# Attention with a relative-position bias: moving x, key/value and null transposes to another PSUM bank, and the products with v behind the scores

## The chip, the cores and the metric

The kernel runs on one core of a Trainium2 chip. The metric is device time in microseconds (us) of one execution; lower is better. A core has TensorE (PE; its weight loads are listed as PEld), VectorE (DVE), ScalarE (ACT), GpSimd (POOL) and SyncE (SP), each with its own queue of instructions that it works through in order. They meet at semaphores.

## What is computed

The kernel adds to x (16 x 512 x 512) one attention layer: layer norm, 16 query heads of 64, one key/value head shared by all heads, normalised queries and keys, a bias by relative position, a null key and value taken from `cond_64`, a causal mask, and an output product with layer norm.

```python
xn = ln(x, g_norm)
q = (xn @ Wq).reshape(b, n, HEADS, DIM_HEAD).transpose(0, 2, 1, 3)
kv = xn @ Wkv
k, v = (kv[..., :DIM_HEAD], kv[..., DIM_HEAD:])
k = jnp.concatenate([nk, k], axis=1)      # null key and value in front
v = jnp.concatenate([nv, v], axis=1)
q, k = l2norm(q) * q_scale, l2norm(k) * k_scale
sim = jnp.einsum('bhid,bjd->bhij', q, k) * SCALE + attn_bias
sim = jnp.where(causal, neg, sim)
attn = jax.nn.softmax(sim, axis=-1)
out = jnp.einsum('bhij,bjd->bhid', attn, v)
out = out.transpose(0, 2, 1, 3).reshape(b, n, HEADS * DIM_HEAD)
return x + ln(out @ Wout, g_out)
```

## The kernel before, in words

The rows of x are worked through in 64 tiles of 128 rows: 16 batch entries, which this text calls batches, of four tiles each. Tile j of a batch attends to j + 1 blocks of 128 keys, so its four tiles have one, two, three and four key blocks. Every engine runs the same outer loop over tiles and 16 head steps per tile, and in each step it issues what the hand-written constants name for that step. Work on one tile is spread over several: in step h of tile t, scores of head h of tile t are made, while q, key and value of tile t + 1 are made, transposed probabilities of head h - 8 are made (so steps 0 to 7 finish the heads 8 to 15 of tile t - 1), and the output product of tile t - 1 runs.

TensorE, in the order of a step: transposes of the probabilities of head h - 8 (L386, one per key block, into one of two banks by the parity of the head); the pieces of other tiles; if h is 0 or 8, the products with v of a group of eight heads (L401); and the scores of head h (L419, L420, into a ring of three banks). The pieces are x transposes (L325), the key/value product (12 matmuls of 144 columns), the q products in two halves of four chunks each, the transpose of the null probabilities (L330), of the key (L351), four groups of q transposes (L361), and eight chunks of the output product with one null product (L376). A chunk is three matmuls of 512 columns, since values are kept as a high and a low half (`three`, L312 to L314).

PSUM has eight banks: three for scores, two for transposed probabilities, `o_bank` for the products with v, `m0` and `m1` for the pieces. Before the change, x transposes, key/value, q half 0 and the output product share `m1`; null transpose, q half 1, key and q transposes share `m0`. Whatever is written to a bank is copied out by ScalarE (the high half) and VectorE (the low half, `lo_half`, L221) before the bank is written again.

ScalarE per step: copy of an even head's transposed probabilities (L469), copies of pieces (x L474, null L479, key/value L483, q and its squares L491 and L493, transposed q L499), copy of the product with v (L505), exponential of head h (L525). VectorE: low halves (L221), copy of an odd head's transposed probabilities (L639), sums of squares (L643), keys (L656, L665), statistics and normalisation of x (L671 to L679), statistics of the output and z (L684 to L691), scores plus bias with their minimum (L701), sums of the softmax (L715, L717), and y (L725). GpSimd: reciprocal roots, null probabilities (L763), the scaling of probabilities (L767, four heads at every fourth step) and normalised q (`q_norm`, L777). SyncE loads x and the mask and stores y; the load of a later x waits until y of the tile that used its buffer is done.

Of the kernel before, what the change touches and what calls it, by code (L numbers as in the profile page):

```python
# [22 lines left out]
def cond_attention_kernel(nc, x, cond, mask, g_norm, wq, wkv, q_scale, k_scale, null_bias,  # L23
                          w0, b0, g0, w1, b1, g1, w2, b2, wout, g_out, table_dram, out):
    f32, f32r, u8 = mybir.dt.float32, mybir.dt.float32r, mybir.dt.uint8
    ALU = mybir.AluOpType
# [39 lines left out]
    with ctx:  # L66
# [209 lines left out]
        def _(pe):  # L276
# [39 lines left out]
            def piece(b, j, h):  # L316
# [4 lines left out]
                if h == X_AT and up:  # L321
                    need(pe, x_norm_done, U + 1)
                    need(pe, z_done, U - 2)
                    for c in range(DC):
                        last = nc.tensor.transpose(m1[:, c * P:(c + 1) * P], x_norm[:, c * P:(c + 1) * P], ident[:])  # L325
                    last.then_inc(xT_made, 1)
                if h == NULL_AT and down:
                    need(pe, null_p_done, 4 * O + 4)
                    need(pe, qTl_ready, min(4 * U, 4 * TILES))
                    nc.tensor.transpose(m0[0:96, 0:P], null_p[:, oj % 2].rearrange("p a h -> p (a h)"), ident[:]).then_inc(null_pT_made, 1)  # L330
                if h == KV_AT and up:
                    need(pe, xTl_ready, U + 1)
                    for c in range(DC):
                        last = three(m1[:, 0:KVN], xT_h[:, c, :], xT_l[:, c, :], wk_h[:, c, :], wk_l[:, c, :], c == 0, c == DC - 1)
                    last.then_inc(kv_made, 1)
                for half, bank in ((0, m1), (1, m0)):
                    for c in range(DC):
                        if h == Q_AT[half][c] and up:
                            if c == 0 and half:
                                need(pe, qTl_ready, 4 * U)  # L340
                                need(pe, null_pT_ready, U - 1)
                            elif c == 0:
                                need(pe, kv_copied, U + 1)
                            cols = slice(half * HALF, (half + 1) * HALF)
                            last = three(bank[:], xT_h[:, c, :], xT_l[:, c, :], wq_h[:, c, cols], wq_l[:, c, cols], c == 0, c == DC - 1)
                            if c == DC - 1:
                                last.then_inc(q_made[half], 1)
                if h == KT_AT and up:
# [14 lines left out]
                for p in range(PAIRS):  # L363
                    if h == OUT_AT[p] and down:
                        if p == 0 and up:
                            need(pe, norm2_done[0], U + 1)
                        elif p == 0:
                            need(pe, null_pT_ready, O + 1)
                        if p % 4 == 0:
                            need(pe, oTl_ready, 2 * O + p // 4 + 1)  # L370
                        last = three(m1[:], oT_h[:, p, :], oT_l[:, p, :], wo_h[:, p, :], wo_l[:, p, :], p == 0, False)
                        if p % 4 == 3:
                            last.then_inc(oT_used, 1)
                        if p == PAIRS - 1:
                            need(pe, null_pT_ready, O + 1)
                            nc.tensor.matmul(m1[:], null_pT[:], null_w[:], start=False, stop=True).then_inc(out_made, 1)  # L376

            def step(b, j, h):
# [10 lines left out]


                bb, jj, hh, there = head_at(b, j, h, LAG_V)
                if there and hh % GROUP == GROUP - 1:
                    T, g = tile_of(bb, jj), hh // GROUP
                    need(pe, pT_even, T * PAIRS + 4 * g + 4)
                    need(pe, pT_odd, T * PAIRS + 4 * g + 4)
                    if g == 0:
                        need(pe, v_copied, T + 1)
                    need(pe, oTl_ready, 2 * T + g)
                    for k in range(jj + 1):
                        for i in range(2):  # L400
                            last = nc.tensor.matmul(o_bank[i * DH:(i + 1) * DH, :], v[:, k, :],  # L401
                                                    probs[:, TR + i:TR + PR:2, k * P:(k + 1) * P],
                                                    start=(k == 0), stop=(k == jj))
                    last.then_inc(pv_made, 1)

                if real(b, j):
# [13 lines left out]
                    nc.tensor.matmul(bank[:, 0:n], q_l1[:, h, :], hm, start=False, stop=True).then_inc(scores_made, 1)  # L420

# [4 lines left out]
        def _(act):  # L426
# [35 lines left out]
            def step(b, j, h):  # L462
# [9 lines left out]
                if up and h == X_AT:  # L472
                    need(act, xT_made, U + 1)
                    nc.scalar.activation(xT_h[:].rearrange("p c n -> p (c n)"), m1[:], ACT.Copy).then_inc(xTh_ready, 1)  # L474
                if real(b, j, -1) and h == NULL_AT:
# [3 lines left out]
                    nc.scalar.activation(null_pT[:], m0[0:96, 0:P], ACT.Copy).then_inc(null_pT_hi, 1)  # L479
                if up and h == KV_AT:  # L480
                    need(act, kv_made, U + 1)
                    need(act, v_copied, U - 1)
                    nc.scalar.activation(kv[:, uj % 2, :], m1[:, 0:KVN], ACT.Copy).then_inc(kv_copied, 1)  # L483
                    need(act, kv_copied, U + 1)
                    nc.scalar.activation(k_squares[:], kv[:, uj % 2, 0:DH], ACT.Square,
                                         accum_out=norm2[:, uj % 2, H:H + 1]).then_inc(k_sq, 1)
                for half, bank in ((0, m1), (1, m0)):
                    if up and h == Q_DONE[half]:
# [11 lines left out]
                ob, oj, hh, there = head_at(b, j, h, LAG_V)  # L500
                if there and hh % GROUP == GROUP - 1:
                    O, g = tile_of(ob, oj), hh // GROUP
                    need(act, pv_made, 2 * O + g + 1)
                    need(act, oT_used, 2 * (O - 1) + g + 1)
                    nc.scalar.activation(oT_h[:, 4 * g:4 * g + 4, :].rearrange("p c n -> p (c n)"), o_bank[:], ACT.Copy).then_inc(oTh_ready, 1)  # L505
# [16 lines left out]
                if there:  # L522
# [4 lines left out]
                    if e % QUAD == QUAD - 1:  # L527
                        q = slice(e - QUAD + 1, e + 1)
                        need(act, null_d_done, T * QUAD + e // QUAD + 1)
                        nc.scalar.activation(null_e[:, ej % 2, q], null_d[:, ej % 2, q], ACT.Exp).then_inc(null_e_done, 1)  # L530

# [4 lines left out]
        def _(dve):  # L536
# [73 lines left out]
            def step(b, j, h):  # L610
                up, (ub, uj) = real(b, j, 1), where(b, j, 1)
                U = tile_of(ub, uj)
                if real(b, j, -1) and h == NULL_AT + 1:
                    ob, oj = where(b, j, -1)
                    need(dve, null_pT_hi, tile_of(ob, oj) + 1)
                    lo_half(nc.vector, null_pT[32:64, :], m0[32:64, 0:P], null_pT[32:64, :]).then_inc(null_pT_ready, 1)
                if up and h == X_AT + 1:
                    need(dve, xTh_ready, U + 1)
# [213 lines left out]
```

## Time and profile before

| | |
|---|---|
| time, median of 3 runs | 2176.81 us (2176.75 to 2177.94) |
| the profiled execution: time | 2176.93 us |
| the profiled execution: span, first to last instruction | 2175.1 us |
| TensorE busy | 1999.5 us, 92% |
| VectorE busy | 1681.6 us, 77% |
| ScalarE busy | 1299.6 us, 60% |
| GpSimd busy | 1288.2 us, 59% |
| DMA queue with the most | 46.07 MB, 6.7% of 16 engines' span |

The busy shares are averages over set-up and the tiles. Matmuls overlap, so a share near 100% does not say that TensorE does all it can. Times in the rows below count from the span's start. The step numbers and head numbers in the text follow the loops; the profile has lines and tiles.

### The profile page before, as it was taken

What the parts mean: (1) busy time and instruction counts of PE and PEld (TensorE: products, weight loads), DVE (VectorE), ACT (ScalarE), POOL (GpSimd) and SP (SyncE); (2) the same over time, 40 slices, a digit from 0 to 9 for tenths busy, and PEclk for the clock granted to TensorE, in tenths of its full rate; (3) what the DMA queues carried; (4) which work ended last, traced back from release to release, by engine and by line L of the source; (5) the groups of instructions that cost most, each with busy time, mean ns of one, the idle gap of its engine ahead of it and who ended that gap; (6) DMA issues with size and microseconds to landing.
All of it is one profiled execution on the core that took longest, in us unless ns stands there. A gap on an engine that the chain in (4) does not pass through costs nothing.

```text
span 2175.1 us, 38994 instructions
## 1 busy us (share of the span) xinstructions
PE 1999.5 (92%) x11288; PEld 1492.8 (69%) x11288; DVE 1681.6 (77%) x5007; ACT 1299.6 (60%) x3965; POOL 1288.2 (59%) x1550
## 2 busy tenths in 40 slices
PE   4589999999999999999999999999999999999997
PEld 1377777777677677777767767777777777776775
DVE  6577787887778787787877778788777878877775
ACT  3266565666666566665666666566666656666664
POOL 0166566566566666566665656666565655665663
PEclk9689999999999999999999999999999999999999
DMA  4200000000000000000000000000000000000000
GB/s 138 94 1 22 20 11 21 21 12 21 21 13 18 22 20 12 20 22 11 20 22 14 18 20 17 15 21 12 20 22 21 11 22 21 12 20 22 11 16 15
DMA packets 28400, 48.56 MB, mean 22 GB/s; under 512 B 4368, under 2 KB 6928, under 8 KB 28192
## 3 DMA queue, kind: packets, MB, share of 16 engines
q1 hardware_dynamic: 28192, 46.07, 6.7%
q8 instruction: 96, 1.57, 0.3%
q14 instruction: 112, 0.92, 0.1%
HBM read 29.24 MB, written 16.82 MB: 21 GB/s over the span
## 4 chain that ended last, share of the span: by engine, by line
PE 53%; issue 15%; POOL 13%; DVE 12%; ACT 4%; DMA 2%; SPq 1%; DVEq 0%; ACTq 0%; POOLq 0%
PE bank L312 9%; PE bank L401 9%; PE bank L313 8%; PE bank L314 8%; POOL probs L767 8%; PE bank L386 6%; DVE probs L701 4%; PE bank L419 4%; PE bank L420 4%; PE bank L361 2%; DVE probs L639 2%; POOL rnorm L756 2%; DMA x_in<-in_x 1%; POOL q_norm L777 1%; ACT probs L525 1%
## 5 line engine op out<-in xcount | busy, mean ns | idle before, releaser
L525 ACT ACTIVATE probs<-probs,neg_max 128x512 f32<-128x512 f32 (+3 forms) x1024 | 575.3, 562 | 597.8 <-DVE neg_max L701 594.3
L701 DVE CUSTOM_DVE_ANT_0 probs<-bank,bias,neg_null_s 128x512 f32<-128x512 f32 (+3 forms) x1024 | 559.1, 546 | 317.8 <-PE bank L420 277.7
L767 POOL TENSOR_TENSOR probs<-probs,rden 128x1024 f32<-128x1024 f32 (+3 forms) x512 | 634.5, 1260 | 0.0
L386 PE MATMUL bank<-ident,probs 128*128 128x128 f32 x2560 | 455.6, 276 | 63.0 <-ACT probs L469 49.0
L386 PEld LDWEIGHTS bank<-ident,probs 128*128 128x128 f32 x2560 | 316.0, 141 | 135.3 <-POOL probs L767 51.5
L763 POOL TENSOR_TENSOR null_p<-null_e,rden 128x12 f32<-128x12 f32 x256 | 53.6, 209 | 592.9 <-DVE rden L717 592.9
L469 ACT ACTIVATE probs<-bank 128x512 f32<-128x512 f32 (+3 forms) x512 | 215.0, 420 | 159.0 <-PE bank L401 154.4
L401 PE MATMUL bank<-probs,v 128*64 128x512 f32 x1280 | 303.8, 604 | 1.4 <-issue 1.4
L419 PE MATMUL bank<-k_hl,q_hh 128*128 128x256 f32 (+2 forms) x768 | 293.6, 383 | 0.0
L756 POOL TENSOR_TENSOR rnorm<-norm2c,neg_half 128x8 f32<-128x8 f32 x128 | 210.9, 1648 | 110.4 <-DVE norm2c L647 108.7
L777 POOL TENSOR_TENSOR q_norm<-q_raw,rnorm 128x512 f32<-128x512 f32 x256 | 266.3, 1040 | 0.1
L312 PE MATMUL bank<-wq_h,xT_h 128*128 128x512 f32 x512 | 227.2, 444 | 37.6 <-ACT kv L483 24.4
L420 PE MATMUL bank<-k_hm,q_l 128*128 128x256 f32 (+2 forms) x768 | 259.8, 338 | 0.0
L639 DVE COPY probs<-bank 128x512 f32<-128x512 f32 (+3 forms) x512 | 245.9, 480 | 3.3 <-PE bank L386 1.0
L312 PE MATMUL bank<-wo_h,oT_h 128*128 128x512 f32 x512 | 228.5, 446 | 0.0
L221 DVE TENSOR_TENSOR q_l<-bank,q_hh 64x512 fp32r<-64x512 f32 x256 | 174.0, 680 | 60.5 <-ACT q_hh L499 60.4
L419 PEld LDWEIGHTS bank<-k_hl,q_hh 128*128 128x128 f32 x768 | 145.6, 190 | 94.8 <-issue 78.7
L313 PE MATMUL bank<-wq_l,xT_h 128*128 128x512 f32 x512 | 204.7, 400 | 0.0
L314 PE MATMUL bank<-wq_h,xT_l 128*128 128x512 f32 x512 | 203.8, 398 | 0.0
L314 PE MATMUL bank<-wo_h,oT_l 128*128 128x512 f32 x512 | 201.3, 393 | 0.0
L313 PE MATMUL bank<-wo_l,oT_h 128*128 128x512 f32 x512 | 201.1, 393 | 0.0
L525 ACT ACTIVATION_READ_ACCUMULATOR probs<-probs,neg_max 128x1 f32 x1024 | 192.7, 188 | 0.0
(128 smaller groups left out, 3587.1 us busy)
## 6 DMA issues: line engine op xcount, KB each, us to landing
x_in<-in_x SPq DMA_DIRECT2D x64, 256.0 KB, 2.9
out<-y SPq DMA_DIRECT2D x64, 256.0 KB, 3.2
bias<-bias_table SPq DMA_DIRECT2D x4, 1024.0 KB, 11.0
probs<-in_L_cond_Wq SPq DMA_DIRECT2D x1, 2048.0 KB, 13.3
probs<-in_L_cond_Wout SPq DMA_DIRECT2D x1, 2048.0 KB, 14.9
bias<-in_L_cond_w SPq DMA_DIRECT2D x1, 1024.0 KB, 8.8
mask_u<-in_mask_BxS_bf SPq DMA_DIRECT2D x16, 64.0 KB, 3.2
bias<-in_L_cond_b SPq DMA_DIRECT2D x2, 256.0 KB, 6.2
```

The source lines that it names most:

```text
L312: nc.tensor.matmul(dst, a_h, b_h, start=first, stop=False)
L313: nc.tensor.matmul(dst, a_h, b_l, start=False, stop=False)
L314: return nc.tensor.matmul(dst, a_l, b_h, start=False, stop=last)
L386: last = nc.tensor.transpose(pT_bank[hh % 2][:, k * P:(k + 1) * P], probs[:, s % TR, k * P:(k + 1) * P], ident[:])
L401: last = nc.tensor.matmul(o_bank[i * DH:(i + 1) * DH, :], v[:, k, :], probs[:, TR + i:TR + PR:2, k * P:(k + 1) * P], start=(k == 0), stop= ...
L419: nc.tensor.matmul(bank[:, 0:n], q_hh[:, h, :], hl, start=True, stop=False)
L420: nc.tensor.matmul(bank[:, 0:n], q_l1[:, h, :], hm, start=False, stop=True).then_inc(scores_made, 1)
L525: nc.scalar.activation(probs[:, (T * H + e) % TR, 0:n], probs[:, (T * H + e) % TR, 0:n], ACT.Exp, bias=neg_max[:, ej % 2, e:e + 1], scale= ...
L639: nc.vector.tensor_copy(probs[:, TR + hh % PR, 0:n], pT_bank[1][:, 0:n]).then_inc(pT_odd, 1)
L701: nc.vector.tensor_tensor_reduce(out=probs[:, (T * H + h) % TR, 0:n], in0=score_bank[(j * H + h) % SR][:, 0:n], in1=bias[:, h, 0:n][:, ::- ...
L767: nc.gpsimd.tensor_tensor(probs[:, at:at + 2, 0:n], probs[:, at:at + 2, 0:n], rden[:, qj % 2, lo:lo + 2].unsqueeze(2).to_broadcast([P, 2, ...
L777: nc.gpsimd.tensor_tensor(q_norm[:, slot, :, :], heads.unsqueeze(2).to_broadcast([P, 4, 2, DH]), rnorm[:, vj % 2, 4 * i:4 * i + 4].unsquee ...
```

## The change

The step constants are new. x transposes and key/value move from the tile after the present one (steps 1 and 4, in `m1`) to the tile after that (steps 11 and 14, in `o_bank`). The null transpose moves from step 6 in `m0` to step 4 in `o_bank`. Q half 0 moves from steps 5 and 6 to 1 and 2, half 1 from 8 and 9 to 5 to 7, with their copies on ScalarE (6 and 9 to 3 and 7) and sums on VectorE (7 and 10 to 5 and 8). The output chunks move from 9 to 14 to 6 to 13, statistics and z of the output from 15 to 14, y from step 3 to step 2 of the next tile, the q transposes from 13, 15, 2 and 4 to 12, 15, 1 and 2. Within a step, TensorE issues the output chunks ahead of the transposes, and the products with v behind the scores; ScalarE copies the product with v behind the exponential; GpSimd makes `q_norm` ahead of the scaling. The waits follow the banks: the products with v wait for the null transpose or the key/value copy of the tile that came through `o_bank` before them, and x transposes for the low half of the last product.

```diff
-    X_AT, KV_AT, NULL_AT, KT_AT = 1, 4, 6, 11
-    Q_AT = ((5, 5, 6, 6), (8, 8, 8, 9))
-    Q_DONE = (6, 9)
-    OUT_AT, OUT_DONE = (9, 10, 10, 11, 12, 12, 13, 14), 14
-    FINISH_AT, Z_AT, Y_AT = 15, 15, 19
-
-    NORM_AT, NORM_TILE = (10, 11, 14, 2), (1, 1, 1, 0)
-    QT_AT, QT_TILE = (13, 15, 2, 4), (1, 1, 0, 0)
-    STATS_AT, X_NORM_AT = 6, 8
+    STATS_AT, X_NORM_AT, X_AT, KV_AT = 6, 10, 11, 14
+    Q_AT = ((1, 1, 2, 2), (5, 5, 6, 7))
+    Q_COPY_AT, Q_SUM_AT = (3, 7), (5, 8)
+    NULL_AT, KNORM_AT, KT_AT = 4, 7, 10
+    OUT_AT, OUT_DONE = (6, 7, 9, 9, 10, 11, 12, 13), 13
+    FINISH_AT, Z_AT, Y_AT = 14, 14, 18
+
+    NORM_AT, NORM_TILE = (7, 7, 12, 0), (1, 1, 1, 0)
+    QT_AT, QT_TILE = (12, 15, 1, 2), (1, 1, 0, 0)
...
-                if h == X_AT and up:
-                    need(pe, x_norm_done, U + 1)
-                    need(pe, z_done, U - 2)
...
+                nxt, L = real(b, j, 2), tile_of(*where(b, j, 2))
+                if h == X_AT and nxt:
+                    need(pe, x_norm_done, L + 1)
+                    need(pe, oTl_ready, 2 * (L - 2))
+                    for c in range(DC):
+                        last = nc.tensor.transpose(o_bank[:, c * P:(c + 1) * P], x_norm[:, c * P:(c + 1) * P], ident[:])
+                    last.then_inc(xT_made, 1)
+                if h == NULL_AT and down:
+                    need(pe, null_p_done, 4 * O + 4)
+                    need(pe, oTl_ready, 2 * O + 1)
+                    nc.tensor.transpose(o_bank[0:96, 0:P], null_p[:, oj % 2].rearrange("p a h -> p (a h)"), ident[:]).then_inc(null_pT_made, 1)
+                if h == KV_AT and nxt:
+                    need(pe, xTl_ready, L + 1)
...
                             elif c == 0:
-                                need(pe, kv_copied, U + 1)
+                                need(pe, xTl_ready, U + 1)
+                                need(pe, z_done, U - 2)
...
                     nc.tensor.matmul(bank[:, 0:n], q_l1[:, h, :], hm, start=False, stop=True).then_inc(scores_made, 1)
+
+                bb, jj, hh, there = head_at(b, j, h, LAG_V)
+                if there and hh % GROUP == GROUP - 1:
+                    T, g = tile_of(bb, jj), hh // GROUP
+                    need(pe, pT_even, T * PAIRS + 4 * g + 4)
+                    need(pe, pT_odd, T * PAIRS + 4 * g + 4)
...
+                    need(pe, oTl_ready, 2 * T + g)
+                    if g:
+                        need(pe, null_pT_ready, T + 1)
+                    elif real(bb, jj, 2):
+                        need(pe, kv_copied, T + 3)
```

The loops that move within a step (the output chunks on TensorE, the copy of the product with v on ScalarE, `q_norm` on GpSimd) are the same lines as before in another place, and not shown.

## Rows read from the trace of the kernel before

**Rows 1.** Windows: one tile of two key blocks, then one batch (engines' busy us).

```profile
core 0: us, PE busy (x) PEld busy (x) DVE busy (x) ACT busy (x) POOL busy (x), PEclk, DMA share, GB/s
1158.17:1185.43 27.26, 25.14 (x150) 19.91 (x150) 22.97 (x77) 17.80 (x62) 17.15 (x25) 1.00 0.06 21
...
1158.17:1286.50 128.33, 121.76 (x703) 91.67 (x702) 101.78 (x309) 79.66 (x247) 80.42 (x97) 1.00 0.05 18
```

**Rows 2.** TensorE's waits, 300 to 2100 us (total us, times, longest).

```profile
PE bank L386 <- ACT probs L469: 42.0, 70, 0.9
PE bank L312 <- ACT kv L483: 21.9, 41, 0.7
PE bank L312 <- DVE null_pT L221: 10.1, 30, 0.6
PE bank L386 <- POOL probs L767: 6.7, 14, 0.5
```

**Rows 3.** Timeline of TensorE, three key blocks (start, us, engine, line, idle).

```profile
1190.75 0.33 PE L420 MATMUL bank<-k_hm,q_l 128*128 128x384 f32 x1
1191.87 0.41 PE L386 MATMUL bank<-ident,probs 128*128 128x128 f32 x2 [0.79 <-ACT probs L469]
...
1200.66 0.39 PE L313 MATMUL bank<-wq_l,xT_h 128*128 128x512 f32 x1
1200.90 0.39 PE L314 MATMUL bank<-wq_h,xT_l 128*128 128x512 f32 x1
```

**Rows 4.** The waits of all engines over the span.

```profile
DVE probs L701 <- PE bank L420: 277.7, 346, 4.0
```

**Rows 5.** Timeline of VectorE, around the start of a tile of two key blocks.

```profile
1157.99 0.69 DVE L684 BATCH_NORM_STATS2 o_st<-bank 128x6 f32<-128x512 f32 x1
...
1159.66 0.34 DVE L701 CUSTOM_DVE_ANT_0 probs<-bank,bias,neg_null_s 128x128 f32<-128x128 f32 x1
...
1163.98 0.68 DVE L221 TENSOR_TENSOR q_l<-bank,q_hh 64x512 fp32r<-64x512 f32 x1 [0.31 <-ACT q_hh L499]
1164.59 0.27 DVE L639 COPY probs<-bank 128x128 f32<-128x128 f32 x1
1164.79 0.47 DVE L701 CUSTOM_DVE_ANT_0 probs<-bank,bias,neg_null_s 128x256 f32<-128x256 f32 x1
...
1165.37 0.75 DVE L725 SCALAR_TENSOR_TENSOR y<-y,o_rs,x_in 128x512 f32<-128x512 f32 x1
1166.04 0.48 DVE L701 CUSTOM_DVE_ANT_0 probs<-bank,bias,neg_null_s 128x256 f32<-128x256 f32 x1
```

**Rows 6.** Timeline of TensorE: light steps, two and four key blocks.

```profile
1169.98 0.27 PE L386 MATMUL bank<-ident,probs 128*128 128x128 f32 x1
...
1170.33 0.38 PE L386 MATMUL bank<-ident,probs 128*128 128x128 f32 x2
...
1233.34 0.49 PE L386 MATMUL bank<-ident,probs 128*128 128x128 f32 x3
...
1234.13 0.60 PE L386 MATMUL bank<-ident,probs 128*128 128x128 f32 x4
```

**Rows 7.** Timeline of VectorE, four key blocks.

```profile
1222.74 0.55 DVE L639 COPY probs<-bank 128x384 f32<-128x384 f32 x1
1223.20 0.74 DVE L701 CUSTOM_DVE_ANT_0 probs<-bank,bias,neg_null_s 128x512 f32<-128x512 f32 x1
...
1223.87 0.69 DVE L221 TENSOR_TENSOR xT_l<-bank,xT_h 128x512 fp32r<-128x512 f32 x1
```

**Rows 8.** Timeline of VectorE: low half of the key, mask, and what follows.

```profile
1180.62 0.29 DVE L221 TENSOR_TENSOR k_hl<-bank,k_hm 64x128 fp32r<-64x128 f32 x1
...
1181.94 0.48 DVE L701 CUSTOM_DVE_ANT_0 probs<-bank,bias,neg_null_s 128x256 f32<-128x256 f32 x1
```

**Rows 9.** Timeline of ScalarE behind a product with v, two key blocks.

```profile
1174.59 0.38 ACT L469 ACTIVATE probs<-bank 128x256 f32<-128x256 f32 x1 [1.30 <-PE bank L401]
1174.87 0.59 ACT L505 ACTIVATE oT_h<-bank 128x512 fp32r<-128x512 f32 x1
1175.48 0.51 ACT L525 ACTIVATE probs<-probs,neg_max 128x256 f32<-128x256 f32 x1
```

More of the change, by code:

```diff
@@ L347, in piece @@
                                 last.then_inc(q_made[half], 1)
+                for p in range(PAIRS):
+                    if h == OUT_AT[p] and down:
+                        if p == 0 and up:
+                            need(pe, norm2_done[0], U + 1)
+                        elif p == 0:
+                            need(pe, null_pT_ready, O + 1)
+                        if p % 4 == 0:
+                            need(pe, oTl_ready, 2 * O + p // 4 + 1)
+                        last = three(m1[:], oT_h[:, p, :], oT_l[:, p, :], wo_h[:, p, :], wo_l[:, p, :], p == 0, False)
+                        if p % 4 == 3:
+                            last.then_inc(oT_used, 1)
+                        if p == PAIRS - 1:
+                            need(pe, null_pT_ready, O + 1)
+                            nc.tensor.matmul(m1[:], null_pT[:], null_w[:], start=False, stop=True).then_inc(out_made, 1)
+                nxt, L = real(b, j, 2), tile_of(*where(b, j, 2))
[11 more added lines that the diff above has]
+                    need(pe, xTl_ready, L + 1)
+                    for c in range(DC):
+                        last = three(o_bank[:, 0:KVN], xT_h[:, c, :], xT_l[:, c, :], wk_h[:, c, :], wk_l[:, c, :], c == 0, c == DC - 1)
+                    last.then_inc(kv_made, 1)
                 if h == KT_AT and up:
@@ L362, in piece @@
                         last.then_inc(qT_made, 1)
[L363 to L376, printed above, removed]
             def step(b, j, h):
@@ L388, in step @@
                 piece(b, j, h)
[L391 to L404, printed above, removed]
                 if real(b, j):
@@ L640, in step @@
                 for half, bank in ((0, m1), (1, m0)):
-                    if up and h == Q_DONE[half] + 1:
+                    if up and h == Q_SUM_AT[half]:
                         need(dve, q_sq[half], U + 1)
@@ L752, in step @@
                 for half in range(2):
-                    if up and h == Q_DONE[half] + 2:
+                    if up and h == Q_SUM_AT[half] + 1:
                         part = slice(half * 8, half * 8 + 8)
@@ L756, in step @@
                         nc.gpsimd.tensor_tensor(rnorm[:, uj % 2, part], norm2c[:, uj % 2, part], neg_half[:, 0:8], ALU.pow).then_inc(rnorm_done, 1)
+                for i in range(4):
+                    if h == NORM_AT[i] and real(b, j, NORM_TILE[i]):
+                        vb, vj = where(b, j, NORM_TILE[i])
+                        V = tile_of(vb, vj)
+                        need(pool, rnorm_done, 2 * V + i // 2 + 1)
+                        need(pool, qT_made, 4 * V + i - 1)
+                        slot = slice(4 * (i % 2), 4 * (i % 2) + 4)
+                        heads = q_raw[:, 4 * i * DH:4 * (i + 1) * DH].rearrange("p (a d) -> p a d", d=DH)
+                        nc.gpsimd.tensor_tensor(q_norm[:, slot, :, :], heads.unsqueeze(2).to_broadcast([P, 4, 2, DH]),
+                                                rnorm[:, vj % 2, 4 * i:4 * i + 4].unsqueeze(2).unsqueeze(3).to_broadcast([P, 4, 2, DH]),
+                                                ALU.mult).then_inc(q_norm_done, 1)
                 qb, qj, qh, there = head_at(b, j, h, 1)
@@ L768, in step @@
                                                 rden[:, qj % 2, lo:lo + 2].unsqueeze(2).to_broadcast([P, 2, n]), ALU.mult).then_inc(scaled, 1)
[L769 to L780 removed]
+                if up and h == 1:
                     need(pool, k_norm2c_done, U + 1)
```

87 lines of the change are left out of this document (36 added, 51 removed).

## Prediction

> **What bounds the kernel.** I read the windows of one batch of four tiles in the steady part first: 128.33 us, TensorE busy 121.76 of them (95%) at a granted clock of 1.00, the 2.4 GHz level. In the tile of two key blocks, where VectorE has most to do beside TensorE's work, it is busy 22.97 of 27.26 us [rows 1]. So TensorE sets the pace, VectorE stands close behind in that tile, and only TensorE's waits can be won. Then I read TensorE's own waits over 1800 us, 14 batches [rows 2]. The reader is to see four kinds: transposes of probabilities held up by ScalarE's copy of an earlier one, q products by the copy of key/value out of their bank, q products by VectorE's half of the null transpose, transposes by GpSimd's scaling.
>
> The listed idle time understates a wait. A matmul of 512 columns is drawn 0.39 us long, but the next starts 0.24 us after it; the 0.79 us gap of a transpose stands in an interval of 1.12 us from start to start [rows 3]. Each listed wait so hides some 0.16 us. The four kinds sum to 80.7 us idle in 155 waits [rows 2]; with 155 x 0.16 = 25 us that is 106 us, 7.5 per batch. That is the lower end. The batch shown has 128.33 - 121.76 = 6.6 us idle [rows 1]; with 155 / 14 = 11 waits that hide 0.16 it loses 8.4, and if 20 shorter ones (which leave no gap) lose 0.16 each, 12: the upper end. I take 10.3 us per batch as what waiting costs now, a little above the middle because the short ones surely exist. In 16 batches that is 165 us, the most that any reordering can give.
>
> **The change, part by part.** No instruction of TensorE, VectorE, ScalarE or GpSimd is added or removed; all of it is order.
>
> *Waits removed.* x, key/value and null transposes leave the two q banks. Q half 0 no longer has the key/value copy in front of it, nor Q half 1 the null transpose: the second and third kind, 21.9 + 10.1 us idle [rows 2], go. Twelve q matmuls now stand in steps 1 and 2 (12 x 0.24 = 2.9 us), where TensorE had little and ran into the two banks of transposes: I count most of the first kind as gone with them. With the scores in front of the products with v, VectorE gets heads 0 and 8 before TensorE turns to a product; it had waited for scores up to 4.0 us at a time [rows 4]. So the reciprocals, and GpSimd's scaling behind them, start earlier. That covers q_norm in front of the scaling, which I cost at nothing: the scaling of heads 12 and 13 is needed at step 4, behind a product with v and four q chunks. If that cover is gone, the transposes wait for GpSimd as now, by the 6.7 us of [rows 2] or more. SP's queue holds the x load behind y, which is finished a step earlier: a gain or nothing.
>
> *New wait 1, step 5.* The transpose of head 13 needs VectorE's copy of head 11 (step 3) out of the same bank. In VectorE's queue that copy now stands behind the low half of the last q transpose (from step 5 to 3), that behind y (from 3 to 2), and that behind the scores of head 2, which TensorE issues after two q chunks and a q transpose. VectorE idles until these scores and then has in a row: scores, y, low half, copy. TensorE meanwhile has three scores and two sets of transposes, for steps 3 and 4 are light. For two key blocks VectorE's pitches are: scores with a small subtraction 0.58, without it about 0.41, y 0.67, low half 0.61, copy of one block 0.20 [rows 5]; with 0.1 for a hand-off, 1.99 us. A light step of TensorE is 1170.33 - 1169.98 = 0.35 us [rows 6]; two, and the null transpose, make 0.75. Wait: 1.24. For four key blocks the scores take 0.67 and the copy of three blocks 0.46 [rows 7], so 2.51 against two light steps of 0.79 [rows 6], 1.63 with the null transpose: 0.88. The other two tiles I estimate at 1.0 each. Sum 4.1 us per batch, 3 to 5: all of these operations stand in the trace.
>
> *New wait 2, step 0.* The products with v of heads 0 to 7 need VectorE's copy of head 7 (step 15). The statistics of the output and z now stand ahead of it, in step 14: 1159.66 - 1157.99 = 1.67 us [rows 5]. Before, they stood behind that copy. It is felt if VectorE comes late. For two key blocks I add VectorE's queue from the low half of the second product to that copy: six scores 2.46, four copies of 0.35 (between those of one and three blocks) 1.4, statistics and z 1.67, three low halves 1.83, key copy and mask 1181.94 - 1180.62 = 1.32 [rows 8], x normalised and the small ones an estimated 1.0 (from y's 0.67 and the subtraction's 0.17): 9.7 us. TensorE's steps 9 to 15 and 0 hold six output chunks and the null product 4.5, eight sets of transposes (0.11 per block: four are drawn 0.60, three 0.49 [rows 6]) and eight scores 3.8, x, key and q transposes and key/value, 25 at the same 0.11, 2.75: 11.05 us. VectorE starts its queue some 1.75 us after the product ends, because ScalarE's copy of the product, 0.59 us, now stands behind the exponential, 0.51, and that behind the copy of a transpose, 0.28, that waits for the product [rows 9]; the rest is hand-offs. 9.7 + 1.75 - 11.05 = 0.4. With none of VectorE's own waits for ScalarE counted it could be 0 in the tiles with more room, with them up to 1.1. I take 0.6 per tile, 2.4 per batch (0 to 4.4).
>
> *New wait 3, and the rest.* That later copy of the product also holds output chunk 4, moved from step 12 to 10. Transpose copy, exponential, copy, low half are 0.28 + 0.51 + 0.59 + 0.61 [rows 5, 9], with hand-offs 2.2 us, against 2.1 us of TensorE (two chunks, a score, two sets of transposes; more with more blocks): 0 to 0.4, taken 0.15 per tile, 0.6 per batch. The last q transpose, now one step behind the one before it (two before), waits for a low half: 0 to 0.3 per tile, 0.25 per batch taken. For hand-offs priced at nothing I add 0.2 per tile, 0.8 per batch.
>
> Waits after: 4.1 + 2.4 + 0.6 + 0.25 + 0.8 = 8.15 us per batch against 10.3. The gain is 2.15 us, times 16 = 34 us. The profiled execution took 2176.93 us (span 2175.1), the median is 2176.81, so nothing is to correct between them: 2176.9 - 34 = 2142.5, and I say 2142.
>
> What a shared bank costs, the trace shows: the q products waited 41 times, 21.9 us, for key/value to be copied out of theirs [rows 2]. The Trainium skill, Perfetto Trace Analysis, section Optimizing Tensor Performance, says that independent groups of matmuls should rotate through different banks, so that emptying one overlaps the next group. The trace agrees with it there. By that rule this change only moves the trouble, since x, key/value and null transposes now share the bank of the products with v. By my sum the copies fit between.
>
> **The rivals.** *Shared bank.* Key/value is made in step 14, and the product with v at step 0 waits for its copy. Between them TensorE has a q transpose, two sets of probability transposes and two scores, some 1.5 us. ScalarE has an exponential, a transpose copy and key/value's own, about 1.1 us. For: ScalarE is late whenever VectorE is. Against: the copy of head 7 comes later still. At the old price, 21.9 us idle and 41 x 0.16 in 14 batches, it is 2 us per batch, and the gain is gone: 2175.
>
> *Slower.* New wait 2 is large because VectorE comes late to step 14. At its full 1.67 us per tile in place of 0.6 the waits are 8.15 + 4.3 = 12.4 per batch, 34 us slower than before; half way, 10.3, nothing. I put this case at 2195. It decides from 0.6 + 2.15/4 = 1.14 us per tile. For: VectorE's 22.97 of 27.26 us [rows 1]. Against: that is the fullest tile; one and four blocks leave more room.
>
> *Faster still.* VectorE keeps up, since heads 0 and 8 reach it earlier, and only new wait 1 is left: 10.3 - 4.1 = 6.2 us per batch, 99 us: 2078.
>
> **Numbers.** Forecast 0.55, faster still 0.13, shared bank 0.10, slower 0.22. The forecast's own range, by the bounds of its waits, is 2108 to 2170. For 8 in 10 it reaches to the other cases: 2092 to 2190. Under 0.2% (4 us) a change can't be told from none here. Faster 0.68, same 0.10, slower 0.22.
>
> **What would show it.** In TensorE's waits the kinds for key/value and null_pT are gone. A new one names transposes and VectorE's copy (step 5, about 1 us a tile), another the products with v and that copy. VectorE's idle time in front of scores falls. If the transposes of step 5 do not wait, I have VectorE's order wrong and the time is nearer 2078. If the products with v wait over 1.14 us a tile, or for key/value's copy, it is not faster. A granted clock under 1.00 in the steady part would make all of it wrong.

## The result, and the profile after

The changed kernel takes 2162.45 us (median of 4 runs, 2160.87 to 2162.51) against 2176.78 for the kernel before (4 runs): a ratio of 0.9932, 95% interval 0.9915 to 0.9949, so 14.3 us or 0.7% less. The forecast was 2142, 34 us less, with a range of 2092 to 2190: sign and range were right, and the gain is less than half of the one worked out. The profiled execution of the changed kernel has a span of 2160.7 us.

The windows of one tile of two key blocks and of its batch, in the columns of [rows 1]:

```profile
1148.50:1175.74 27.24, 24.30 (x146) 19.24 (x146) 22.28 (x78) 17.85 (x60) 17.41 (x24) 1.00 0.07 20
1148.50:1276.10 127.60, 120.00 (x702) 90.67 (x702) 100.48 (x309) 80.48 (x247) 80.57 (x97) 1.00 0.06 18
```

The batch is 0.73 us shorter than in [rows 1], at the same granted clock of 1.00. One batch is a small sample. From the first scores of a batch to the first scores of the next, the 14 batches from the second on take 128.67 us before and 127.64 after, in the mean: 1.03 us less, 14.4 in all, which is the whole gain. (The first batch is 6.6 us shorter, and what stands before it and behind the last one is longer by as much. Two of the 14 batches before take 129.4 us, with the granted clock at 0.50 for a part of each; without these two the difference is 0.9 per batch.) TensorE's idle time in the batch shown is not smaller: 127.60 - 120.00 = 7.6 us against 6.6. TensorE's waits over 300 to 2100 us, which answer to [rows 2]:

```profile
PE bank L387 <- DVE probs L646: 62.4, 56, 1.3
PE bank L312 <- DVE oT_l L221: 15.4, 26, 1.0
PE bank L404 <- DVE neg_max L708: 14.0, 14, 1.3
PE bank L421 <- issue: 12.0, 28, 0.5
PE bank L387 <- ACT probs L473: 0.4, 1, 0.4
```

All four kinds of [rows 2] are gone, but for one wait of 0.4 us. In their place stand four others: transposes of probabilities behind VectorE's copy (56 times, one per tile: step 5), output chunks behind the low half of the product with v, the first scores of a batch behind VectorE (14 times, one per batch), and products with v (L421; this view names no releaser). For the last kind the timeline shows it (key/value's copy, VectorE's copy of head 7, the product):

```profile
1175.50 0.28 ACT L489 ACTIVATE kv<-bank 128x144 f32<-128x144 f32 x1
...
1176.68 0.42 DVE L646 COPY probs<-bank 128x256 f32<-128x256 f32 x1
...
1177.20 0.65 PE L421 MATMUL bank<-probs,v 128*64 128x512 f32 x2 [0.35 <-issue]
```

The product starts 0.10 us after VectorE's copy has ended (1176.68 + 0.42 = 1177.10). Key/value's copy out of the shared bank had ended 1.42 us before the product. In sum, the trouble has moved from ScalarE and GpSimd to VectorE. VectorE itself, over the whole span, answers to [rows 4]:

```profile
DVE probs L708 <- PE bank L405: 120.0, 181, 1.9
```

It waits for scores 120.0 us in place of 277.7. So it does get heads 0 and 8 earlier, as forecast.

To compare waits that leave no gap I took, from the records of the trace, each interval between the starts of two matmuls of TensorE less the shortest usual one (the 5th percentile) of the same pair, over 14 batches. A short step from a transpose to the first matmul of a chunk or of scores is counted together with the matmul behind it. How that is done moves "all the rest", and with it the sums, by up to 0.5; the rows above it stay. In us per batch:

| | forecast | after | after, without q_norm's hold (run e12_qnorm_after_rden) |
|---|---|---|---|
| transposes of step 5 | 4.1 | 5.2 | 5.2 |
| products with v, step 0 | 2.4 | 1.0 | 0.1 |
| output chunk 4 | 0.6 | 2.1 | 2.2 |
| last q transpose | 0.25 | 0.4 | 0.4 |
| first scores of a batch | none | 1.2 | 1.2 |
| hand-offs | 0.8 | 1.3 (all the rest) | 1.4 |
| sum | 8.15 | 11.2 | 10.5 |

The kernel before comes to 12.0 by the same count (forecast: 10.3), so 0.8 per batch was won by this count, and 1.03 by the length of the batches, where 2.15 was forecast.

### The profile page after: what moved, and what is told of

Its sections match the earlier page's. It is cut to its first block, busy times and chain, and to the rows that moved or that the text cites. A ratio compares the mean times of both kernels' runs of the same rounds, so it can differ in the third digit from the quotient of the medians.

```text
span 2160.7 us, 39058 instructions
## 1 busy us (share of the span) xinstructions
PE 1968.2 (91%) x11288; PEld 1473.2 (68%) x11288; DVE 1651.8 (76%) x5007; ACT 1311.8 (61%) x3965; POOL 1294.8 (60%) x1550
## 4 chain that ended last, share of the span: by engine, by line
PE 67%; DVE 16%; issue 8%; ACT 5%; DMA 1%; SPq 1%; DVEq 0%; ACTq 0%; POOL 0%
PE bank L421 12%; PE bank L387 10%; PE bank L312 9%; PE bank L313 9%; PE bank L314 9%; PE bank L405 5%; PE bank L404 5%; PE bank L376 5%; DVE probs L708 4%; DVE probs L646 2%; DVE q_l L221 2%; DVE norm L650 2%; ACT probs L525 2%; DVE oT_l L221 2%; ACT oT_h L537 1%
## 5 line engine op out<-in xcount | busy, mean ns | idle before, releaser
L387 PE MATMUL bank<-ident,probs 128*128 128x128 f32 x2560 | 460.7, 278 | 74.8 <-DVE probs L646 70.8
L421 PE MATMUL bank<-probs,v 128*64 128x512 f32 x1280 | 302.9, 601 | 14.8 <-issue 14.6
L404 PE MATMUL bank<-k_hl,q_hh 128*128 128x256 f32 (+2 forms) x768 | 301.0, 392 | 0.0
L221 DVE TENSOR_TENSOR oT_l<-bank,oT_h 128x512 fp32r<-128x512 f32 x128 | 88.6, 692 | 245.5 <-ACT oT_h L537 245.5
L763 POOL TENSOR_TENSOR rnorm<-norm2c,neg_half 128x8 f32<-128x8 f32 x128 | 216.8, 1694 | 7.0 <-DVE norm2c L654 5.4
L505 ACT ACTIVATE q_hh<-bank 128x512 fp32r<-128x512 f32 x256 | 151.1, 590 | 71.1 <-PE bank L376 69.4
## 6 DMA issues: line engine op xcount, KB each, us to landing
probs<-in_L_cond_Wq SPq DMA_DIRECT2D x1, 2048.0 KB, 14.4
```

Source lines behind the costliest of these rows:

```text
L387: last = nc.tensor.transpose(pT_bank[hh % 2][:, k * P:(k + 1) * P], probs[:, s % TR, k * P:(k + 1) * P], ident[:])
L404: nc.tensor.matmul(bank[:, 0:n], q_hh[:, h, :], hl, start=True, stop=False)
```

## The experiments

Eleven kernels ran. The times below are medians. Each ratio is to the kernel before, timed beside it.

**First scores of a batch.** In the changed kernel, the timeline around the start of a batch (start, us, engine, line, idle before):

```profile
1243.32 0.68 DVE L646 COPY probs<-bank 128x512 f32<-128x512 f32 x1
1243.92 0.74 DVE L708 CUSTOM_DVE_ANT_0 probs<-bank,bias,neg_null_s 128x512 f32<-128x512 f32 x1
...
1244.81 0.30 PE L404 MATMUL bank<-k_first,q_hh 128*128 128x128 f32 x1 [0.96 <-DVE neg_max L708]
...
1245.15 3.65 PE L421 MATMUL bank<-probs,v 128*64 128x512 f32 x16
```

The ring of three score banks starts anew with each batch, and 64 heads are not a multiple of three: head 0 of a batch takes the bank of the head just before it. TensorE has to wait until VectorE has read that one. The run lets the banks go round over the whole run:

```diff
-                    before = ring_before(j * H + h, SR)
-                    need(pe, biased, b * NT * H + before + 1)
-                    bank = score_bank[(j * H + h) % SR]
+                    need(pe, biased, T * H + h - SR + 1)
+                    bank = score_bank[(T * H + h) % SR]
...
-                    nc.vector.tensor_tensor_reduce(out=probs[:, (T * H + h) % TR, 0:n], in0=score_bank[(j * H + h) % SR][:, 0:n],
+                    nc.vector.tensor_tensor_reduce(out=probs[:, (T * H + h) % TR, 0:n], in0=score_bank[(T * H + h) % SR][:, 0:n],
```

> Against the changed kernel (2162.45 us) the three score banks are taken in turn over the whole run, not anew in each batch; all else is the same. Theory: the 1.2 us that TensorE waits for VectorE once per batch, at the first scores of a batch, is the price of scores in front of the products with v, since that bank was last used by the score just before. The wait should vanish, and the products with v behind it then wait for VectorE's copy of head 7 for some 0.3 us: 0.9 us x 16 = 14 us less, 2148. Rival: TensorE and VectorE are level there anyway, and the wait only moves to the products with v: within 4 us of 2162.

Measured: 2146.88 us, ratio 0.9859 (0.9844 to 0.9874), 15.6 us under the changed kernel. The kind L404 behind neg_max is gone from TensorE's waits. The theory holds. (The wait was 1.2 us per batch, some 20 us in all; the products with v wait 0.2 us per batch more without it.)

**Why that wait is new: the reorder by itself.** The kernel before, with the loop of the products with v moved behind the scores of its step and nothing else:

```diff
                    nc.tensor.matmul(bank[:, 0:n], q_l1[:, h, :], hm, start=False, stop=True).then_inc(scores_made, 1)
+
+                bb, jj, hh, there = head_at(b, j, h, LAG_V)
+                if there and hh % GROUP == GROUP - 1:
...
+                    last.then_inc(pv_made, 1)
```

> The kernel before with one part of the change alone: products with v behind the scores of their head; banks, steps and the orders of the other engines stay. Theory: feeding VectorE ahead of the products is worth by itself about what its undoing cost in the changed kernel, 49 us, less the first scores' wait that comes with it (1.2 us per batch, 19 us): 2178 - 30 = 2148 or lower. Rival: the old waits for the key/value and null copies and the transposes of steps 2 to 4 don't hang on VectorE's start, and the reorder only brings the new wait: 2178 to 2197.

Measured: 2225.03 us, ratio 1.0218 (1.0201 to 1.0235), 47 us slower than before. TensorE's waits of that run, 300 to 2050 us:

```profile
PE bank L386 <- ACT probs L469: 40.2, 66, 0.9
PE bank L404 <- DVE neg_max L701: 27.4, 13, 2.1
PE bank L312 <- ACT kv L483: 24.7, 53, 0.7
```

The old kinds are still there, and the first scores wait 2.1 us at a time. Before, a product with v of 3.65 us stood between the last scores of a batch and the first of the next, and hid that wait (kernel before):

```profile
1254.65 3.65 PE L401 MATMUL bank<-probs,v 128*64 128x512 f32 x16
1258.23 0.33 PE L419 MATMUL bank<-k_first,q_hh 128*128 128x128 f32 x1
```

There is a second loss. Windows of 1 us around a batch start of this run (busy us of PE, PEld, DVE, ACT, POOL, then the granted clock):

```profile
1278.00:1279.00 1.00, 0.00 (x0) 0.00 (x0) 1.00 (x3) 0.00 (x0) 0.56 (x1) 1.00 0.00 0
1279.00:1280.00 1.00, 0.52 (x4) 0.48 (x6) 0.96 (x4) 0.63 (x2) 0.00 (x0) 1.00 0.03 8
1280.00:1281.00 1.00, 1.00 (x6) 0.26 (x6) 0.65 (x5) 0.28 (x3) 0.23 (x2) 0.77 0.00 0
1281.00:1282.00 1.00, 1.00 (x6) 0.39 (x4) 0.00 (x0) 0.00 (x0) 1.00 (x1) 0.50 0.00 0
```

TensorE was idle, and behind that its granted clock falls to 0.50, the 1.2 GHz level, in the product with v. From first scores to first scores, 8 of 14 batches of this run take some 132.5 us and 6 take 130.7; the granted clock fell to 0.50 behind the start of just these 8. So the next run has the reorder and the banks in turn over the whole run, on the kernel before:

> The kernel before with the products with v behind the scores and, in addition, the score banks in turn over the whole run. The reorder alone took 2225.0 us, 48 above the kernel before, and TensorE's first scores of a batch waited there 2.1 us for VectorE's reading of the bank, 13 times in 14 batches. Theory: that wait, opened by the reorder because the scores no longer have the products with v in front of them, is most of the loss: 16 x 2.1 = 34 us come back, 2188 to 2194. Rival: the products with v that now come behind the first scores are the loss (ScalarE's copy of them and the transposes behind it come later), the wait is only moved to the next instruction: 2215 to 2225.

Measured: 2175.11 us, ratio 0.9981 (0.9969 to 0.9992), 50 us under the run before: more than the 34 expected. Its batches take 128.4 us; 14 x (130.7 - 128.4) = 32 for the wait and 8 x 1.8 = 14 for the clock make 46 of the 50. The start of the last batch, not among the 14, has the same wait and the same fall of the clock: 4 more. The first scores come without a wait:

```profile
1253.79 0.60 PE L386 MATMUL bank<-ident,probs 128*128 128x128 f32 x4
1254.15 0.31 PE L403 MATMUL bank<-k_first,q_hh 128*128 128x128 f32 x1
...
1254.49 3.65 PE L416 MATMUL bank<-probs,v 128*64 128x512 f32 x16
```

So the whole loss of the reorder alone comes from this one wait and the lower clock behind it, and without it the reorder is worth next to nothing in the old schedule (0.2%). The banks in turn were not run there without the reorder; TensorE's waits of the kernel before have no first scores behind VectorE that they could win.

**The reorder in the changed kernel.** The changed kernel with the products with v ahead of the scores again:

```diff
+                bb, jj, hh, there = head_at(b, j, h, LAG_V)
+                if there and hh % GROUP == GROUP - 1:
...
                    before = ring_before(j * H + h, SR)
```

> Against the changed kernel the products with v stand in front of the scores of their head again; every other part of the change stays. Theory: the reorder pays by feeding VectorE before TensorE turns to a product (it waited 278 us for scores before, 120 after); without it VectorE starts each half tile later by the product, 0.9 to 3.6 us, and the waits at steps 5 and 10 and for the copy of head 7 grow by more than the 1.2 us per batch that it gives back at the first scores: 2175 to 2200. Rival: the reorder is worth nothing or harms, the first scores' wait being its only effect: 2143.

Measured: 2211.0 us, ratio 1.0153 (1.0136 to 1.017). The reorder is worth 49 us in the new schedule, and the moves without it lose 33 against the kernel before. Waits of TensorE, 300 to 2050 us (L404 is here the product with v):

```profile
PE bank L387 <- DVE probs L645: 59.2, 53, 1.3
PE bank L404 <- issue: 35.9, 67, 0.8
PE bank L312 <- DVE oT_l L221: 23.5, 54, 1.0
```

More than expected, and the direction the theory had. The products with v wait 67 times where the changed kernel has 27 such waits in this stretch, and those that wait start 0.10 us after VectorE's copy, as above. That the scores in front had given VectorE the time for its late copy is the likely reason; no run shows it by itself.

**q_norm ahead of the scaling.** The changed kernel with q_norm behind the scaling again (the `for i in range(4)` loop on GpSimd, moved behind it):

> The changed kernel with q_norm behind GpSimd's scaling again, all else as changed. Theory: GpSimd's order is worth nothing either way, since the scaling is needed four steps later and q_norm one or two: within 4 us of 2162. Rival: q_norm behind up to 3.8 us of scaling comes late for the q transposes of steps 1 and 2: those then wait up to 0.5 us per tile, 2162 + 32 = 2194.

Measured: 2147.29 us, ratio 0.9859 (0.9844 to 0.9874): 15.2 us under the changed kernel, which neither theory had. The trace shows why. A stretch of the changed kernel:

```profile
1172.11 1.04 POOL L772 TENSOR_TENSOR q_norm<-q_raw,rnorm 128x512 f32<-128x512 f32 x1 [1.48 <-PE bank L376]
...
1172.66 0.52 DVE L722 TENSOR_TENSOR den<-sums,null_e 128x4 f32<-128x4 f32 x1
...
1173.21 0.18 DVE L724 RECIPROCAL rden<-den 128x4 f32<-128x4 f32 x1
1173.30 0.65 DVE L221 TENSOR_TENSOR q_l<-bank,q_hh 64x512 fp32r<-64x512 f32 x1
```

VectorE's addition of the sums, four elements a row, takes 0.52 us and ends when GpSimd's q_norm ends (1172.66 + 0.52 = 1173.18, 1172.11 + 1.04 = 1173.15). Over 300 to 2050 us that addition (min, median, max in ns), in the changed kernel and then with q_norm behind the scaling:

```profile
L722 DVE TENSOR_TENSOR den<-sums,null_e x219: 148/158/719, 302.2 to 2044.7; 128x4 f32<-128x4 f32 x110
```

```profile
L722 DVE TENSOR_TENSOR den<-sums,null_e x220: 146/159/165, 306.8 to 2043.3; 128x4 f32<-128x4 f32 x110
```

In the changed kernel 41 of the 219 take more than 0.25 us, and every one of the 41 ends 0.015 to 0.019 us after a q_norm. In step 12 the mean is 0.42 us in the changed kernel and 0.16 with q_norm behind; 64 x 0.26 = 17 us, near the 15.2. The run that tells a held VectorE from a late scaling keeps q_norm ahead of the scaling, but lets it start only when VectorE has the reciprocals:

```diff
                        need(pool, qT_made, 4 * V + i - 1)
+                        qb, qj, qh, there = head_at(b, j, h, 1)
+                        if there and h % QUAD == 0:
+                            need(pool, rden_done, tile_of(qb, qj) * 4 + qh // QUAD + 1)
```

> The changed kernel with one wait more: in a step where GpSimd has both q_norm and a scaling, q_norm stays ahead of the scaling but does not start before VectorE has the reciprocals of that scaling. So VectorE's addition of the sums (4 elements a row) can no longer fall together with q_norm, while the scaling starts no earlier than in the changed kernel. Theory 1, VectorE's addition is held until GpSimd's q_norm ends, and that made VectorE late: the time is near that with q_norm behind the scaling, 2147 to 2152 us, and the addition takes 0.16 us at step 12 in place of 0.42. Theory 2, what q_norm ahead of the scaling costs is the scaling's delay: the time is as in the changed kernel or above, 2162 to 2170, though the addition is short.

Measured: 2147.04 us, ratio 0.9855 (0.9839 to 0.9871), the same as with q_norm behind the scaling. The timeline:

```profile
1170.01 0.15 DVE L722 TENSOR_TENSOR den<-sums,null_e 128x4 f32<-128x4 f32 x1
1170.19 0.18 DVE L724 RECIPROCAL rden<-den 128x4 f32<-128x4 f32 x1
1170.54 1.04 POOL L775 TENSOR_TENSOR q_norm<-q_raw,rnorm 128x512 f32<-128x512 f32 x1 [2.38 <-DVE rden L724]
...
1171.71 2.04 POOL L788 TENSOR_TENSOR probs<-probs,rden 128x512 f32<-128x512 f32 x2
```

The scaling still stands behind q_norm and the 15 us are won: what costs is the addition that is held. In both runs TensorE's waits have no products with v any more.

**y, the chain of step 5.** The timeline of the changed kernel, tile of two key blocks:

```profile
1155.01 0.36 PE L404 MATMUL bank<-k_hl,q_hh 128*128 128x256 f32 x1
...
1155.53 0.48 DVE L708 CUSTOM_DVE_ANT_0 probs<-bank,bias,neg_null_s 128x256 f32<-128x256 f32 x1 [1.05 <-PE bank L405]
...
1155.93 0.74 DVE L732 SCALAR_TENSOR_TENSOR y<-y,o_rs,x_in 128x512 f32<-128x512 f32 x1
...
1156.60 0.67 DVE L221 TENSOR_TENSOR q_l<-bank,q_hh 64x512 fp32r<-64x512 f32 x1
...
1157.20 0.27 DVE L646 COPY probs<-bank 128x128 f32<-128x128 f32 x1
...
1157.62 0.30 PE L387 MATMUL bank<-ident,probs 128*128 128x128 f32 x1 [1.33 <-DVE probs L646]
```

It is the chain that the forecast named, link by link: in [rows 5] the copy stood ahead of the next scores and y behind them, and no low half between. Taking y out of it:

```diff
-    FINISH_AT, Z_AT, Y_AT = 14, 14, 18
+    FINISH_AT, Z_AT, Y_AT = 14, 14, 16
```

> Against the changed kernel y moves from step 2 to the end of step 0, where VectorE is idle. Theory: the wait at step 5 (1.1 to 1.5 us per tile) is VectorE's row of score, y, low half and copy; without y's 0.67 us it falls by about 0.6 to 0.65 per tile, as ScalarE's copy then comes just in time: 64 x 0.6 = 38 us less, 2124. Rival: ScalarE's copy of the last q transpose is what is late, y only fills the gap: under 10 us less, the wait of step 5 as long as before. A second rival: the time saved at step 5 comes back at output chunk 4 and the products with v, about half, 2143.

Measured: 2134.28 us, ratio 0.9801 (0.9786 to 0.9815), 28 us under the changed kernel, between the two expectations. In TensorE's waits, 300 to 2050 us, the transposes fall from 59.9 us, 54 times, to this, while output chunk 4 rises from 14.4:

```profile
PE bank L387 <- DVE probs L646: 27.5, 55, 0.7
PE bank L312 <- DVE oT_l L221: 22.3, 28, 1.2
```

That is 32.4 us less and 7.9 more in 13.7 batches, so 38 less and 9 more in 16: 29, near the 28 measured. The theory's gain came in full, and a part of it went back to output chunk 4, as the second rival had it.

**ScalarE's copy of the product.** In [rows 9] the copy of the product came ahead of the exponential. In the changed kernel:

```profile
1165.83 0.51 ACT L525 ACTIVATE probs<-probs,neg_max 128x256 f32<-128x256 f32 x1 [0.53 <-DVE neg_max L708]
1166.34 0.58 ACT L537 ACTIVATE oT_h<-bank 128x512 fp32r<-128x512 f32 x1
1166.95 0.69 DVE L221 TENSOR_TENSOR oT_l<-bank,oT_h 128x512 fp32r<-128x512 f32 x1 [0.86 <-ACT oT_h L537]
1167.69 0.51 PE L312 MATMUL bank<-wo_h,oT_h 128*128 128x512 f32 x1 [0.95 <-DVE oT_l L221]
```

ScalarE sits idle 0.53 us for VectorE's minimum, the exponential runs, and only then comes the copy, for which VectorE and, behind it, TensorE wait. The run has the copy ahead of the exponential, as before:

```diff
+                    nc.scalar.activation(oT_h[:, 4 * g:4 * g + 4, :].rearrange("p c n -> p (c n)"), o_bank[:], ACT.Copy).then_inc(oTh_ready, 1)
...
-                    nc.scalar.activation(oT_h[:, 4 * g:4 * g + 4, :].rearrange("p c n -> p (c n)"), o_bank[:], ACT.Copy).then_inc(oTh_ready, 1)
```

> Against the changed kernel ScalarE copies the product with v ahead of the exponential again, as the kernel before did. Theory: the wait of TensorE for VectorE's low half of the product at output chunk 4 (about 1.9 us per batch, 1.2 of it in the tile of two key blocks) comes from the exponential in front: it should fall to under 0.3 us per batch, 25 us less, 2137. Rival: VectorE is what is late, and the wait stays, for the low half stands behind its sums in any case; or the exponential, now later, holds the reciprocals and GpSimd: no change or slower by up to 10 us.

Measured: 2130.55 us, ratio 0.9781 (0.9765 to 0.9797), 32 us under the changed kernel; the output chunks no longer wait for oT_l. The theory holds, and the gain is more than its 25.

**Together.** Banks in turn, y at step 16 and the copy ahead of the exponential:

> The changed kernel with the three edits at once: score banks in turn over the whole run, y at the end of step 0, ScalarE's copy of the product ahead of the exponential. They touch three different waits of TensorE. Theory: the gains add up, 15.6 + 28 + 32 = 76 us less than the changed kernel's 2162: 2087, and of its waits there stay 0.5 us per tile at step 5 and the copy of head 7. Rival: VectorE is the bound by then in the tile of two key blocks, and half is given back: 2125.

Measured: 2086.44 us, ratio 0.9583 (0.9569 to 0.9597). 15.6 + 28.2 + 31.9 = 75.7 us, and 76.0 were measured: the gains add up. The waits are not quite apart from one another, though. Over 300 to 2050 us the early copy takes 18.9 us off output chunk 4 here, 14.4 in the changed kernel, and the products with v wait 16.2 us here, 11.6 there; the two differences cancel. Then statistics and z of the output back at step 15 (and y at 17), to see whether they hold up the products with v:

```diff
-    FINISH_AT, Z_AT, Y_AT = 14, 14, 16
+    FINISH_AT, Z_AT, Y_AT = 15, 15, 17
```

> The three edits, and statistics and z of the output back in step 15, behind the copy of head 7, with y in step 1. Theory: the wait of the products with v for that copy (0.6 and 0.4 us in the tiles of two and three key blocks, some 0.4 at the batch's start, 1.4 per batch) goes: 16 x 1.4 = 22 us less than with the three edits alone, 2065. Rival: z now holds q half 0 at step 1 or makes VectorE late for steps 1 to 5: no gain or slower, 2087 to 2100.

Measured: 2131.04 us, ratio 0.9785 (0.977 to 0.9799), 45 us over the three edits: the direction of the rival, and more than it said. VectorE itself is slower in this run: y takes 1.16 us at the median, 0.74 with the three edits alone, and 83 of 222 subtractions null_d, 28 of 228 there, end 0.02 us after a q_norm. Each y of that stretch ends 0.55 us after a scaling of GpSimd. The two make some 39 us there. That this hold by GpSimd is the loss was not tested by itself. The products with v wait no more, and the last q transpose does, once a tile:

```profile
PE bank L376 <- DVE q_l L221: 45.4, 56, 1.1
```

And q_norm behind the scaling as the fourth edit:

> The changed kernel with four edits at once: score banks in turn over the whole run, y at step 0 of the tile after next (Y_AT 16), ScalarE's copy of the product ahead of the exponential, and q_norm behind GpSimd's scaling again. The first three together measured 2086.4 us; q_norm behind the scaling alone won 15.2 us. Theory: the fourth edit acts on VectorE's lateness at step 12 to 0, which y at step 0 has not removed, so most of it adds up: 2072 to 2078. Rival: with y at step 0 and the copy early VectorE has room at the end of the tile, the products with v no longer wait there, and the fourth edit brings nothing: 2084 to 2089.

Measured: 2083.81 us, ratio 0.9566 (0.9552 to 0.958), 2.6 us under the three edits: the rival had it. The intervals of the two ratios overlap, so these 2.6 us are not clear of noise. Waits of TensorE, 300 to 2050 us, with three edits and then with four:

```profile
PE bank L420 <- issue: 16.2, 43, 0.5
```

```profile
PE bank L420 <- issue: 5.9, 26, 0.5
PE bank L376 <- POOL q_norm L782: 4.8, 15, 2.4
```

The products with v (L420) do wait less, but q transposes now wait for the later q_norm, up to 2.4 us. This version has the lowest median of all, 4.3% under the kernel before.

## Why the prediction came out as it did

**Right.** The four kinds of wait of [rows 2] went. VectorE's idle time in front of scores fell, 277.7 to 120.0 us. Step 5 became TensorE's largest wait, by the chain named. No row of TensorE's waits has the products with v behind key/value's copy, and where a product waited in the rows above, key/value's copy had ended 1.42 us before it. The shared bank costs nothing that shows, and that rival is out. So the rule on rotating banks that was weighed with it (the Trainium skill, Perfetto Trace Analysis, section Optimizing Tensor Performance) did not decide here, though the copies share a bank: they fit between, as the sum said.

**The step that failed: the sum of the waits after, 8.15 us per batch.** By the count above it is 11.2, against 12.0 before. These parts were off.

*A term was missing.* The scores ahead of the products with v were entered as a gain for VectorE and nothing else. What the product had hidden, VectorE's last reading of the bank that head 0 takes, was not asked. The first scores of each batch wait for it: 1.2 us per batch, and 15.6 us came back without it (run e1_ring). In the kernel before with the reorder alone it is 2.1 us per batch and a lower clock behind it, 50 us (runs e10_reorder_alone and e13_reorder_ring). With this term gone the time is 2147, within 5 us of the forecast; part of that is errors that cancel.

*An edit was costed at nothing.* "That covers q_norm in front of the scaling, which I cost at nothing": the argument asked only whether the scaling comes in time. It does; GpSimd's scaling is not among TensorE's waits. But q_norm now runs while VectorE adds the sums, and holds it: 15.2 us (runs e9_qnorm_back and e12_qnorm_after_rden). The products with v wait 1.0 us per batch for VectorE's copy of head 7, and 0.1 without the hold. New wait 2 (2.4 forecast) had the right place and half of the cause. Statistics and z ahead of that copy leave 0.1, not 2.4, once the hold is gone; VectorE keeps up better than the sum of its queue said. But they have a part in it: with them behind the copy again (run e8_z15) the products do not wait either, though the hold is there. The rival "slower", which needed 1.14 us per tile there, was far off.

*Two sizes.* New wait 3 was 2.1 per batch, not 0.6: the sum had the exponential start at once, but ScalarE first sits idle for VectorE's minimum (0.53 us in the rows above). Putting the copy back gave 32 us. New wait 1 was 5.2, not 4.1. In the tile of two key blocks it was 1.49 by the count, not 1.24. From VectorE's start on the scores to the transpose the rows show 2.09 us (1155.53 to 1157.62), where 1.99 was worked out. TensorE's work meanwhile covers 2.09 - 1.49 = 0.60, where 0.75 was counted, since VectorE starts only 0.52 us after TensorE began those scores. Without y, 28 us came back. The waits before were 12.0, not 10.3, and new wait 2 was smaller than forecast; both hid part of these errors. The lower end of the waits before had left out two kinds of TensorE's waits that the same view lists, normalised q (4.9 us, 14 times) and VectorE's copy (2.1 us, 12 times): 0.8 per batch with 0.16 each. The forecast's own range, 2108 to 2170, does not follow from the bounds of its waits either: those sum to 3.8 and 13.0 us per batch, 2073 to 2220.

That the reorder is worth 49 us in the new schedule and next to nothing in the old (2175.11 us, ratio 0.9981, with the banks in turn) was shown by the runs. Why it pays only together with the moves was not: the waits say that products with v then come before VectorE's late copy, but what made that copy later in the new schedule wasn't undone part by part.

## What to carry to other kernels

Before work is moved, ask what it hides where it stands: here 3.65 us of products with v covered a reading of a bank, and a ring of banks that starts anew at a loop's edge made the wait appear just there. For an engine that is moved to run earlier, ask what other engine runs beside it then, and not only whether its own result comes in time. A queue of an engine is priced with its waits in it: the operation behind a waiting one (ScalarE's copy behind an exponential) starts late by that wait too. A hold of one engine by another stands in no list of waits; the spread of one operation's durations shows it.

## What the runs showed of the hardware

A VectorE addition of four elements a row, 0.16 us alone, was held until GpSimd's q_norm had ended: 0.52 us in the rows above, up to 0.72, with nothing in the waits to show it, since it counts as VectorE's busy time. The Trainium skill, SBUF — State Buffer, section Who interferes with whom, states it: a VectorE instruction with two inputs in SBUF contends with a GpSimd instruction that reads SBUF. The trace agrees: den is made from sums and null_e, q_norm from q_raw and rnorm, and where q_norm starts after the addition it takes 0.15 us.

This addition is not the only one. In both kernels other small operations of VectorE are stretched now and then until an operation of GpSimd ends (min, median, max in ns; the changed kernel, then the kernel before):

```profile
L654 DVE TENSOR_SCALAR norm2c<-norm x109: 171/175/1081, 301.5 to 2029.6; 128x8 f32<-128x8 f32 x109
```

```profile
L708 DVE TENSOR_TENSOR null_d<-neg_max,neg_null_s x217: 161/163/1060, 301.1 to 2043.2; 128x4 f32<-128x4 f32 x109
```

The long ones of null_d end 0.02 us after a q_norm, those of norm2c 0.03 us after a q_norm or a scaling. With the three edits (run e6_three) the normalisation of x takes 1.35 us at the median, where its shortest is 0.54; its 41 long ones all end 0.28 us after a scaling. What these holds cost in time no run shows.

An idle time of TensorE of about 2 us at the start of a batch was followed by a granted clock of 0.50 in some batches and not in others (8 of 14 with the reorder alone). In the changed kernel, where TensorE's longest wait of 300 to 2100 us is 1.3 us, the granted clock stayed at 1.00 from 130 to 2100 us.
